# First LayerNorm by chunks during pass B alone, convolution begun with two of three node groups, last second LayerNorm in the next graph's steps

**Trace summary.** One profiled execution on the slowest core, in us unless ns is written; L12 is line 12 of the kernel. 1 busy time (PEld: TensorE's weight loads), 2 busy tenths in 40 slices (PEclk: granted clock), 3 DMA queues, 4 the chain that ended last, 5 costly groups with the idle time before them and its releaser, 6 DMA issues. The chain is left out here.

```text
span 7342.7 us, 105502 instructions
## 1 busy us (share of the span) xinstructions
PE 6612.0 (90%) x40854; PEld 2974.1 (41%) x40854; DVE 5987.3 (82%) x8700; ACT 3195.0 (44%) x3563; POOL 1213.1 (17%) x836
## 2 busy tenths in 40 slices
PE   6999899998999989999899989999899998989989
PEld 3333343334433344333443334433354333533334
DVE  6999479994799948998389984999749997499964
ACT  2555325552255523555135551455514554155541
POOL 1221022210221102221022200222002220022200
PEclk9999999999999999999999999999999999999999
DMA  3111121101211021110211102111021110211102
GB/s 90 54 60 43 27 73 59 59 34 39 68 56 60 28 51 61 57 61 20 57 57 61 61 15 66 59 57 60 9 72 58 53 65 8 74 58 57 56 11 60
DMA packets 204105, 380.47 MB, mean 52 GB/s; under 512 B 87108, under 2 KB 126660, under 8 KB 203616
## 3 DMA queue, kind: packets, MB, share of 16 engines
q1 hardware_dynamic: 179576, 367.66, 16.7%
q10 hardware_dynamic: 24040, 6.14, 0.4%
HBM read 346.89 MB, written 26.88 MB: 51 GB/s over the span
## 5 line engine op out<-in xcount | busy, mean ns | idle before, releaser
L901 ACT ACTIVATE E<-pB 125x1000 f32<-125x1000 f32 x2168 | 2167.9, 1003 | 2198.8 <-PE pB L500 2198.4
L704 DVE SCALAR_TENSOR_TENSOR pB<-pB,MT 125x1000 f32<-125x1000 f32 x2168 | 2645.3, 1220 | 169.8 <-PE pB L487 159.7
L677 DVE CUSTOM_DVE_ANT_0 pA<-pA,M 125x1000 f32<-125x1000 f32 x2112 | 2529.6, 1198 | 284.8 <-PE pA L444 132.0
L487 PE MATMUL pB<-FS,FO 96*125 96x500 bf16 x4336 | 1386.1, 402 | 378.5 <-ACT E L901 376.6
L444 PE MATMUL pA<-FO,FS 96*125 96x500 bf16 x4224 | 1331.4, 397 | 125.7 <-DVE cm L677 84.3
L1013 POOL TENSOR_SCALAR M<-A 125x1000 bf16<-125x1000 f32 x588 | 601.9, 1024 | 4791.8 <-DVE cm L677 2374.1
L500 PE MATMUL pB<-FQ,FO 98*125 98x500 bf16 x4336 | 1292.5, 379 | 0.2
L617 PE MATMUL pB<-AT,MT 125*64 125x500 fp8e4 x10368 | 1190.8, 377 | 21.4 <-DVE MT L807 21.4
L510 PE MATMUL pO<-E,VA 125*17 125x500 f32 x9216 | 1196.1, 591 | 4.8 <-ACT E L901 4.8
L487 PEld LDWEIGHTS pB<-FS,FO 96*125 96x125 bf16 x4336 | 431.0, 136 | 1441.2 <-ACT E L901 1384.0
L889 ACT COPY MT<-misc 125x1000 bf16<-125x1000 bf16 x588 | 586.2, 997 | 581.1 <-PE misc L462 571.1
(11 more groups left out here) (86 smaller groups left out, 2596.2 us busy)
## 6 DMA issues: line engine op xcount, KB each, us to landing
A<-in_adj SPq DMA_DIRECT2D x588, 488.3 KB
scratch<-E SPq DMA_DIRECT2D x54, 375.0 KB, 2.7
FO<-scratch SPq DMA_DIRECT2D x54, 375.0 KB, 12.4
FS<-scratch SPq DMA_DIRECT2D x294, 62.5 KB, 4.1
E<-in_x SPq DMA_DIRECT2D x54, 125.0 KB
X<-in_x SPq DMA_DIRECT2D x8, 750.0 KB
out<-H ACTq DMA_DIRECT2D x8, 750.0 KB
MT<-in_L_gnn_Ws SPq DMA_DIRECT2D x6, 16.0 KB
```

Of the source, the lines that this page charges most:

```text
L487: last = mm(bank_b(k, u)[0:P, a, 0:C], FO[0:KS, h, P * i:P * i + P], FS[:, slot(k, 3), h, :], start=True, stop=True)
L677: v.tensor_tensor_reduce(pu, pu, banks(M16[:, p % 3, :]), 1.0, NEG, ALU.add, ALU.max, cm[:, p // NJ % 2, h, p % NJ:p % NJ + 1]).then_inc(m ...
L704: v.scalar_tensor_tensor(out=pu, in0=pu, scalar=0.0, op0=ALU.max, in1=MT[:, slot(k, 2), i, :].unsqueeze(1).broadcast_to([P, 2, C]), op1=AL ...
L901: nc.scalar.activation(banks(E[0:P, u % 4, :]), bank_b(k, u)[0:P, :, 0:C], ACT.Exp, scale=0.2).then_inc(exp_done, 1)
```

**Old kernel.**

| what | value |
|---|---|
| time, median of three runs | 7343.33 us (7342.23 to 7347.33) |
| the profiled execution's own time | 7344.81 us |
| its span in the profile | 7342.7 us |
| PE busy | 6612.0 us, 90% |
| DVE busy | 5987.3 us, 82% |
| ACT busy | 3195.0 us, 44% |
| PE `L599` waiting for DVE `L780` (first LayerNorm) | 115.5 us in 8 times, longest 14.4 us |
| DVE split of one group's messages, `L802`, `L805`, `L807` | 0.69, 0.43 and 0.69 us |
| DVE `finish_step`, 256 elements a partition (`L721`, `L725`, `L728`) | 0.42, 0.41 and 0.45 us |

**Computes.**

```python
def layer0(x, adj):                                # 4 heads of 16
    feats = einsum("bnf,hfo->bhno", x, kernel)
    f_self, f_other = x @ att1, x @ att2           # per head
    a = adj[None]
    s = a * (f_self @ f_other.T)
    s = where(s >= 0, s, 0.2 * s) / 4 + where(a == 0, -1e9, 0)
    p = softmax(s, -1) * (a != 0)
    return relu(p @ feats + bias).reshape(-1, N, 64)

def layer1(X, A):                                  # three layers
    for l in (0, 1, 2):
        X = A @ (X @ Wm[l].T) + X @ Ws[l].T + b[l] # relu after l = 0, 1
    return X

x = layernorm(x + layer0(x, adj))                  # first LayerNorm
x = layernorm(x + layer1(x, adj))                  # second LayerNorm
```

**Modification.**

- The first LayerNorm is done by chunks. Sum, mean, centring and variance of chunks 0 to 4 (`center_nodes`, 35 instructions of 256 elements a partition or fewer) stand one in each step of pass B alone; the root for them is taken after the last exponential, and they are scaled while the sixth chunk's result is transposed. Only chunk 5 is centred behind its `finish_step`.
- Nodes are transposed for the convolution by group: groups 0 and 1 first, group 2 (which needs chunk 5) at slot 24 of the first convolution, its messages at slot 36 instead of 26.
- The last group's second LayerNorm stands in steps 0 to 5 of the next graph's chunk 1. SP instead of ACT issues the store, ahead of the load of row piece 3 of that chunk; POOL waits for the last convolution instead of the store. TensorE's wait for that LayerNorm moves to the first value matmul.
- Projections, chunk 0 and loads behind the last graph are left out.

Parts of the diff:

```diff
@@ SP
             def load_rows(b, run, k):
                 for p in range(PIECES):
+                    if k == 1 and p == 3 and b >= 1:
+                        store_result(b - 1)
                     sp.wait_ge(m16_ready, upto(run, k, PIECES, p + 1))
...
+            def store_result(b):
+                sp.wait_ge(y_done, (b + 1) * GROUPS)
+                apart(sp)
+                sp.dma_start(out_v[b], TMP).then_inc(y_out, 16)
...
-                start_graph((b + 1) % B, b + 1)
+                if b + 1 < B:
+                    start_graph(b + 1, b + 1)
+            store_result(B - 1)
+            sp.wait_ge(y_out, (B + 1) * 16)
@@ TensorE
-                if l == 0:
+                if l == 0 and b + 1 < B:
                     c = b * NC + (NC + 2 * j + s // 36)
...
-                    if j == 0 and s in (2, 26):
-                        messages(b, 0, 1 + s // 24)
+                if l == 0 and j == 0:
+                    if s == 2:
+                        messages(b, 0, 1)
+                    if s == 24:
+                        turn_nodes(b, 2)
+                    if s == 36:
+                        messages(b, 0, 2)
...
+            def turn_nodes(b, j):
+                pe.wait_ge(x1_done, b * (GROUPS + 1) + (j + 1 if j < 2 else GROUPS + 1))
...
             def convolutions(b):
-                pe.wait_ge(x1_done, b + 1)
                 pe.wait_ge(at_done, (b + 1) * T)
-                for j in range(GROUPS):
...
+                turn_nodes(b, 0)
+                turn_nodes(b, 1)
+                pe.wait_ge(placed["result"], nth(b, NC - 1, "result", 0))
                 messages(b, 0, 0)
...
                 convolutions(b)
-                pe.wait_ge(ln2, (b + 1) * (8 * GROUPS) - 7)
@@ VectorE
+            def center_nodes(b, c, i):
+                half, at = c // GROUPS, CT * (c % GROUPS)
+                q = slice(CT * c, CT * c + CT)
+                xq = H0[:, q, :]
...
+                if i == 0:
+                    v.tensor_tensor(xq, X1_by_tile[:, half, at:at + CT, :], xq, ALU.add).then_inc(ln1, 1)
+                if i == 1:
+                    v.tensor_reduce(mean[:, q], xq, AX.X, ALU.add).then_inc(ln1, 1)
...
+                if i == 6:
+                    v.tensor_scalar(var[:, q], var[:, q], 1.0 / F, EPS, ALU.mult, ALU.add).then_inc(ln1, 1)
+            def scale_nodes(b, c, both):
...
-                body(b, 1)
+                for r in range(UNITS):
+                    step(b, 1, r)
+                    if b >= 1 and r <= 5:
+                        for i in ((0, 1), (2, 3), (4, 5), (6,), (7,), (8,))[r]:
+                            second_layernorm(b - 1, GROUPS - 1, i)
...
-                body(b, NC)
-                body(b, NC + 1, LAG + 11)
-                dve.wait_ge(x_res, (b + 1) * 16)
-                dve.wait_ge(fin, (b + 1) * (5 * NC))
-                for i in range(9):
-                    first_layernorm(b, i)
+                for r in range(UNITS):
+                    step(b, NC, r)
+                    i = r - LAG - 1
+                    if 0 <= i < 7 * (NC - 1):
+                        center_nodes(b, i // 7, i % 7)
+                for r in range(LAG + 6):
+                    step(b, NC + 1, r)
+                invert_std(b, 0)
+                for c in range(GROUPS):
+                    scale_nodes(b, c, c < GROUPS - 1)
+                for r in range(LAG + 6, LAG + 11):
+                    step(b, NC + 1, r)
+                for i in range(7):
+                    center_nodes(b, NC - 1, i)
+                split_messages(b, 0, 0)
+                invert_std(b, 1)
+                scale_nodes(b, NC - 1, False)
                 convolutions(b)
@@ ScalarE
+                copy_nodes(b, 0)
+                copy_nodes(b, 1)
                 high_part(b, 0, 0)
+                root1(b, 1)
...
+                for r in range(LAG + 6):
+                    if r == LAG + 1:
+                        root1(b, 0)
+                    step(b, NC + 1, r)
                 convolutions(b)
-                root2(b, GROUPS - 1)
-                act.wait_ge(y_done, (b + 1) * GROUPS)
-                apart(act)
-                act.dma_start(out_v[b], TMP).then_inc(y_out, 16)
@@ GpSimd
-                            pool.wait_ge(y_out, (b + 1) * 16)
+                            pool.wait_ge(acc_full, b * (LAYERS * GROUPS))
```

More of the change, by code:

```diff
@@ L177, in build @@
         assert 2 * T * 3 * F <= T * C
+        SQUARES = MT[:, 0, :, :].rearrange("p t c -> p (t c)").bitcast(F32)[:, 0:CT * F].rearrange(
+            "p (t f) -> p t f", f=F)
         REST = OT[0:P, :]
@@ L183, in build @@
         TMP_by_half = TMP.rearrange("p (h i) f -> p h i f", h=2)
+        H0_by_half = H0[:, :, :].rearrange("p (h i) f -> p h i f", h=2)
         free = E[:, :, :].rearrange("p s c -> p (s c)")
@@ L249, in build @@
         ln1 = sem("ln1")
+        rstd_done = sem("rstd_done")
         ln2 = sem("ln2")
@@ L377, in _ @@
                 load_queries(2, 2)
-                with sp.Fori(2, NC - 1) as k:
-                    load_rows(b, b, (k, 0))
-                    sp.wait_ge(sm_full, upto(b, (k, -1), UNITS, 0))
+                for k in range(2, NC - 1):
+                    load_rows(b, b, k)
+                    sp.wait_ge(sm_full, upto(b, k - 1, UNITS, 0))
                     apart(sp)
@@ L385, in _ @@
                 apart(sp)
-                sp.dma_start(X1, x_v[b]).then_inc(x_res, 16)
+                for h in range(2):
+                    sp.dma_start(X1_by_tile[:, h, :, :], x_v[b, :, HALF * h:HALF * h + HALF, :]).then_inc(x_res, 16)
                 load_rows(b, b, NC - 1)
@@ L506, in values_b @@
                 pe.wait_ge(exp_done, upto_b(b, k, UNITS, 2 * i + 4))
-                if i == 0 and not (isinstance(k, int) and k == 0):
+                if i == 0 and k >= 1:
                     pe.wait_ge(ot_done, upto(b, k, 1, 0))
+                if i == 0 and k == 0 and b >= 1:
+                    pe.wait_ge(ln2, b * (8 * GROUPS) - 7)
                 for h in range(H):
@@ L582, in between @@
                 at = (l * GROUPS + j) * SLOTS + s - STEP_FROM
-                if at >= 0 and at % STEP_EVERY == 0 and at // STEP_EVERY < UNITS // 2:
+                if b + 1 < B and at >= 0 and at % STEP_EVERY == 0 and at // STEP_EVERY < UNITS // 2:
                     if at == 0:
@@ L588, in between @@
                         step(b + 1, 0, at // STEP_EVERY * 2 + r)
+            def turn_nodes(b, j):
+                pe.wait_ge(x1_done, b * (GROUPS + 1) + (j + 1 if j < 2 else GROUPS + 1))
+                apart(pe)
+                bank = (pA[:, 0, :], pA[:, 1, :], pB[:, 1, 0, :])[j]
+                for i in range(CT):
+                    last = nc.tensor.transpose(bank[:, P * i:P * i + P],
+                                               X[:, (CT * j + i) * 2 * F:(CT * j + i + 1) * 2 * F], id_p)
+                last.then_inc(xt_full, 1)
             def convolutions(b):
-                pe.wait_ge(x1_done, b + 1)
-                apart(pe)
                 pe.wait_ge(at_done, (b + 1) * T)
                 apart(pe)
-                for j in range(GROUPS):
[L597 to L601, removed]
+                turn_nodes(b, 0)
+                turn_nodes(b, 1)
+                pe.wait_ge(placed["result"], nth(b, NC - 1, "result", 0))
+                apart(pe)
                 messages(b, 0, 0)
@@ L674, in maximum_a @@
                 dve.wait_ge(sn_full, upto(b, k, UNITS, u + 1))
-                apart(dve)
                 pu = bank_a(k, u)[0:P, :, 0:C]
@@ L780, in layernorm_step @@
                     v.tensor_tensor(dst, xq.rearrange(order, h=2), bc(rstd).rearrange(order, h=2), ALU.mult).then_inc(done, 1)
-            def first_layernorm(b, i):
-                layernorm_step(i, H0[:, :, :], slice(0, T), b * 8, b * (GROUPS + 1) + 1, ln1, X1, X1,
-                               X1_by_tile, "p (h i) f -> p h i f", x1_done)
+            def center_nodes(b, c, i):
[3 more added lines that the diff above has]
+                if i == 0:
+                    if c == 0:
+                        dve.wait_ge(x_res, (b + 1) * 32)
+                    dve.wait_ge(fin, (b * NC + c + 1) * 5)
+                else:
+                    dve.wait_ge(ln1, (b * NC + c) * 7 + i)
+                if i == 0:
+                    v.tensor_tensor(xq, X1_by_tile[:, half, at:at + CT, :], xq, ALU.add).then_inc(ln1, 1)
+                if i == 1:
+                    v.tensor_reduce(mean[:, q], xq, AX.X, ALU.add).then_inc(ln1, 1)
+                if i == 2:
+                    v.tensor_scalar(mean[:, q], mean[:, q], 1.0 / F, None, ALU.mult).then_inc(ln1, 1)
+                if i == 3:
+                    v.tensor_tensor(xq, xq, mean[:, q].unsqueeze(2).broadcast_to([P, CT, F]), ALU.subtract
+                                    ).then_inc(ln1, 1)
+                if i == 4:
+                    if c == 0:
+                        dve.wait_ge(at_done, b * T + (NC - 1) * CT)
```

(89 more changed lines are left out.)

**After the run.** Change in run time: -2.2%.

The changed kernel takes 7181.38 us (median of four runs, 7177.85 to 7191.59), the kernel before beside it 7342.78 us: a ratio of 0.9783, 95% interval 0.9769 to 0.9798, or 161 us less. The experiments ran later in two sets on two chips, where the kernel before took 7352.75 and 7354.5 us; so their ratios to it are compared, and stretches of the traces.

A forecast was written before the change was run, and what follows sets the result against it. The prediction took TensorE to be bound by VectorE's chain between attention and convolution, and to be full in the convolution. It summed 7343 - 104 - 45, rounded to 7193 us, with a range of 7160 to 7225 us.

The forecast's parts named there:

- the new start: Between attention and convolution: the first convolution matmul should start near 816.4 us instead of 830.2.
- only chunk 5's centring stays behind the finish: Behind chunk 5's finish at 811.2 us: its seven centring instructions remain, about 2.5 us.
- the split stays: Ahead of the convolution: the split of the first messages remains behind chunk 5's finish, about 1.9 us.
- the root and scaling of the rest hardly delay the finish: Ahead of chunk 5's finish: the root's table load and the scaling may delay it by 0.8 us.
- the 35 centring instructions of chunks 0 to 4 fit there, barely: Pass B alone, VectorE busy 25.88 of 35 us: the instructions fit barely at about 0.35 us each.
- The useless ninth graph: Behind the last graph: leaving out projections and chunk 0 saves an estimated 45 us, once.
- the period of the convolution's slots: Convolution: 24 matmuls take 2.72 us of a 3.95 us period; a pair of units costs 1.23, 24 pairs 30 us.
- TensorE being full there: Convolution: TensorE is full, so the pairs of units standing among its slots cost time, 30 us for 24 pairs.
- The moved second LayerNorm: Chunk 1, VectorE 20.00 of 20 us busy: hardly gains; piece 3's load 1 or 2 us late against similar gain; zero.
- 13 us less a graph: From the pause before the convolution, with one node transposition now among its slots: 104 us less in eight graphs.
- The way to slower that the prediction named: Centring stretches each pass B by 12 us or more (16 assumed) and the load stalls chunk 1: 7405 us; slower 0.03.
- the load behind the store: Chunk 1, piece 3's load: expected 1 or 2 us late; in the slower case stalls of 12 us and more, seven graphs.

**Why the prediction was right, and where its sizes were off.**

**The main cause: the first LayerNorm left the chain between the last value matmul and the first convolution matmul.** TensorE's pause there was 22.8 us in each graph and is 8.8; over eight graphs 182.4 us became 70.5, and the 112 us are more than two thirds of the 161 us measured. The prediction put the new start at 9.0 us behind the last value matmul, from three statements that held: only chunk 5's centring stays behind the finish (2.66 us, forecast 2.5), the split stays (1.9 us), and the root and scaling of the rest hardly delay the finish (it ends 4.2 us behind the last value matmul instead of 3.7; up to 0.8 us more was allowed). The reason given for the 2.5 us does not give them: a sixth of a 1.76 us pass is 0.29 us, but an instruction on 256 elements took 0.42 us, and 2.5 us is what seven at 0.35 make.

**What made it possible was the idle time of VectorE in pass B alone.** The prediction said that the 35 centring instructions of chunks 0 to 4 fit there, barely. VectorE went from 25.88 to 30.81 us busy of 35, so 4.2 us were left: 22 instructions at 0.35 us would have made 33.6, but their records overlap those of `relu_b` by some 0.1 us. Pass B alone (its last 43 units, a unit being one `relu_b`) kept its time to a tenth of a microsecond, 583.9 us in eight graphs. The timeline of the changed kernel shows how:

```profile
747.18 1.21 DVE L730 SCALAR_TENSOR_TENSOR pA<-pA,MT 125x1000 f32<-125x1000 f32 x1
...
748.29 0.42 DVE L820 TENSOR_TENSOR H<-X,H 125x256 f32<-125x256 f32 x1
...
749.13 1.21 DVE L730 SCALAR_TENSOR_TENSOR pB<-pB,MT 125x1000 f32<-125x1000 f32 x1 [0.42 <-PE pB L502]
...
749.76 0.64 PE L502 MATMUL pB<-FS,FO 96*125 96x500 bf16 x2 [0.24 <-ACT E L988]
750.25 0.41 DVE L822 TENSOR_REDUCE mean<-H 125x4 f32<-125x256 f32 x1
...
750.58 1.20 DVE L730 SCALAR_TENSOR_TENSOR pB<-pB,MT 125x1000 f32<-125x1000 f32 x1
...
753.02 0.64 PE L502 MATMUL pB<-FS,FO 96*125 96x500 bf16 x2 [0.24 <-ACT E L988]
```

Between one `relu_b` (L730) and the next there stands one centring instruction of 0.42 us or less, and TensorE's matmuls of the next scores keep their period, 749.76 to 753.02 us for a pair of units. With the same instructions behind pass B instead, the pauses were 147.4 us in all instead of 70.5, and the kernel took 7268.1 us on a chip where the kernel before took 7352.8. So 77 of the 112 us are hidden work, not saved work.

**The start with two of three groups of nodes transposed** gives about the rest: with all three groups transposed first, the pauses were 107.5 us in all, 37 us more; the whole time rose by only some 17 us, which the scatter of the runs does not tell from 37. The prediction had folded this into the new start and did not price it alone. Part of the price is the clock: behind 5 us without work for TensorE the granted clock was 0.50 instead of 1.00, and the first messages took 1.91 us instead of 1.11.

**The useless ninth graph** was mis-sized. The prediction took 30 us from the period of the convolution's slots and estimated 45 us with the projections; the last convolution went from 211.2 to 161.2 us, 50 us, and that part alone took the kernel before from 7352.8 to 7300.9 us. The step from TensorE being full there to every removed matmul being won was right. In the trace of the kernel before, the matmuls that went took 29.3 us for scores, 16.8 for projections and 8.6 for turns of masks and shifts; their records overlap others, so the sum is a few us too high. The 30 us for the scores agree with that, and it was the 15 left for the rest that came out about 5 us short.

**The moved second LayerNorm** was counted as zero, and no gain was measured: on one chip the kernel took 7196.2 us with it moved and 7193.6 us with it at the graph's end and the store on ScalarE's queue. The first `relu_b` behind a convolution comes 1.2 to 1.3 us earlier, but VectorE is busy 20.00 of 20 us in chunk 1 and has the same instructions to do. Runs that scatter by 10 us leave a gain or a loss of a few us open.

**Left over.** The first seven convolutions became longer by 1.2 us each, 8.2 us together; the third group's transposition among their slots, 0.65 us, is part of it. With all three groups transposed first, and so without it, the seven were still 6.6 us longer than before; what makes the rest was not separated. The prediction's 13 us less a graph held this almost exactly, since two small misses cancel: 112 less 8 is 104 us, where it had 110 less 6. In the sum (7343 - 104 - 45 is 7194; the prediction wrote 7193) the forecast lay 12 us above the measured 7181: 5 us are the ninth graph. The two traced runs lie 167 us apart, 6 more than the medians. They show 3.3 us less before the first unit and 14.2 us less within pass A and B, 4.3 us more behind the convolutions. Some 10 of the 14.2 us are falls of TensorE's clock, told below (four of 4.0 to 4.5 us before; one of 4.0 and one of 2.6 us after), which differ between traces of one and the same kernel, so I don't count them as the change's.

The way to slower that the prediction named did not come: the centring stretched nothing, and the load behind the store stalled chunk 1 by about a microsecond at most.

**What to carry to other kernels.**

Look for the serial chain between two stages whose bounding engine only waits, and for the stage ahead of it where the engine that works the chain has gaps; work that can be cut by chunk goes into those gaps, one short instruction between two of the stage's own, and the test is that the stage's period stays the same. Then start the next stage with the inputs that are ready and slip the late ones in where it is full anyway. Work that was only moved into a stage that the same engine bounds bought nothing that could be measured.

**What the runs showed of the hardware.**

**VectorE's smallest instructions wait for GpSimd.** In graph 4 of the changed kernel units 5 to 20 (a unit is one `relu_b`; these stand in chunk 1) took 40.4 us, some 4.5 us more than in the others. The timeline there:

```profile
3705.03 2.70 POOL L1119 TENSOR_SCALAR AT<-MT 125x3000 uint8<-125x3000 bf16 x1
...
3705.80 0.15 DVE L712 TENSOR_REDUCE mx<-cm 125x4 f32<-125x12 f32 x1
...
3707.81 1.03 POOL L1112 TENSOR_SCALAR M<-A 125x1000 bf16<-125x1000 f32 x1
3708.17 0.67 DVE L716 SCALAR_TENSOR_TENSOR mx<-mx 125x4 f32<-125x4 f32 x1
...
3708.91 1.86 POOL L1099 TENSOR_SCALAR FQ<-FS 96x2000 bf16<-96x2000 bf16 x1
...
3709.88 0.92 DVE L719 CAST shift<-mx 125x4 bf16<-125x4 f32 x1
...
3710.85 5.52 POOL L1119 TENSOR_SCALAR AT<-MT 125x3000 uint8<-125x3000 bf16 x2
...
3711.81 1.76 DVE L721 TENSOR_TENSOR shift<-mx,shift 125x4 bf16<-125x4 f32 x1
```

The maximum over 12 elements a partition (L712) takes its usual 0.15 us in the middle of an adjacency conversion on GpSimd. But the multiply and maximum (L716), the cast (L719) and the subtraction (L721), on 4 elements each and 0.17 to 0.24 us in the mean of all, take 0.67, 0.92 and 1.76 us, 2.8 us more together (the rest of the 4.5 us was not traced), and they end with what GpSimd was doing: the mask ends at 3708.84 and L716 at 3708.84, `quarter` at 3710.77 and L719 at 3710.80, the first of two adjacency conversions (5.52 us together) half way at 3713.6 and L721 at 3713.57. The Trainium skill, "SBUF — State Buffer", section "Who interferes with whom", says that a VectorE instruction with two SBUF inputs, or in a two-port mode, and a GpSimd instruction that reads SBUF block each other for a whole instruction, and that a reduction never does. The rows agree with both, though no run here took GpSimd's work away. The whole trace bears them out. L712 began 120 of 192 times while GpSimd worked and never took over 0.17 us. With GpSimd idle, L716 and L721 (192 each) never took over 0.17 us either. Begun while it worked, all 9 such L716 took 0.24 to 1.69 us and 21 of 24 such L721 took 0.72 to 1.76 us, and each of these 30 ended within 0.02 us of the end of GpSimd's instruction; the other three L721 had begun within 0.02 us of its start and took 0.16 us. The store's place alone does not do it: the first trace with the store back on ScalarE has the same loss in graph 4, 40.8 us for units 5 to 20 instead of 35.3.

**The clock falls in some graphs and not in others, at the same instructions.** Windows of the changed kernel at the end of pass A's last chunk, the same work in graph 0 and in graph 1:

```profile
707.80:718.00 10.20, 8.86 (x28) 2.37 (x28) 4.06 (x8) 2.20 (x3) 0.00 (x0) 0.50 0.01 2
1593.85:1604.05 10.20, 8.86 (x51) 3.29 (x52) 6.28 (x10) 5.15 (x7) 0.00 (x0) 1.00 0.00 1
```

In graph 0 the granted clock is 0.50, the lower of its two levels, for 10.2 us; TensorE does 28 matmuls in them and VectorE waits 4.8 us for two units. In graph 1 the clock stays at 1.00; TensorE does 51 matmuls and VectorE waits 2.6 us for the same two units. From the first `relu_b` of the chunk before the last to that of the last, the fall costs 4.0 us (114.6 against 110.6). The kernel before had it in four graphs of eight, the changed one in one and, shorter, in another; its second trace in one, and the kernel with three groups first in none. With the centring behind pass B seven graphs of eight have it in some length. What sets it off was not found; with 4 us a graph it can make much of the scatter of some 10 us between runs of one kernel.
